# One gate moved to a later step, its mix cut into halves, the third layer four steps later

## Chip, core and metric

The program runs on one core of a Trainium2 chip. The metric is the device time of one execution in microseconds (us); lower is better. The core has a matrix engine (TensorE, PE in the profile), VectorE (DVE), ScalarE (ACT), GpSimd (POOL) and SyncE (SP), which here issues the loads from memory. The engines run side by side and meet only at semaphores. TensorE's clock has two levels, 1.2 and 2.4 GHz; the profile gives it as a share of the higher one.

## The reference

x is two sequences of 1024 tokens with 256 features, in float32. Four residual layers follow each other, and each takes its weights by an index of the sequence:

```python
x = x + layernorm(x + relu(x @ W1 + b1) @ W2 + b2) * gamma + beta          # "layer 0"
e = (gelu(x @ Wi0[t]) * (x @ Wi1[t])) @ Wo[t]                              # "layer 1": an expert ...
s = (gelu(x @ sWi0) * (x @ sWi1)) @ sWo                                    # ... and a shared part, 256 -> 1024 -> 256
w = softmax(relu(concat(e[:, 0], s[:, 0]) @ g0) @ g1)                      # two weights per sequence, from its first token
x = x + e * w0 + s * w1
x = x + x @ weight[s].T + bias[s]                                          # "layer 2", 256 -> 256
x = x + concat(gelu(x @ W1 + b1) @ W2 + b2, gelu(...) @ We[s] + be[s])     # "layer 3", 256 -> 1024 -> 256
```

## The kernel before

The 2048 tokens are four chunks of 512 columns, chunks 0 and 1 in the first sequence, 2 and 3 in the second; features lie on the 128 partitions in two blocks. Every float32 product is made of three passes of TensorE over an upper and a lower half of each operand (`product3`, lines 354, 355, 358), so each activation must be split in two: ScalarE copies the upper half, VectorE subtracts it from the whole to get the lower half. Weights are split in the same way as they arrive: SyncE loads a piece into one of four slots (`raw`), and GpSimd (for some, ScalarE) splits it (line 270 the upper half, line 273 the lower).

Layer 1 of a chunk has 16 steps, 8 of the expert and 8 of the shared part. Step s has an "up" part of 12 matmuls (gelu half and linear half, into the two banks of `up[s % 2]`) and a "down" part of 6, which lags two steps. Between them ScalarE makes the gelu (L627), VectorE multiplies by the linear half (L742), ScalarE copies the upper half (L631) and VectorE makes the lower half (L744). `acc_a` collects the expert's output, `acc_b` the shared one; the former is copied to `e_out`, whose memory is that of `x2h`.

Which engine does what in which step is written out by hand. Chunk 0's gate, mix and layer 2 run inside chunk 1's layer 1 (`layer1_second` on TensorE, the `WOVEN_L2` tables on ScalarE and VectorE). VectorE forms the gate's products (`gate_input`, L762 to L770), TensorE sums them over partitions (`gate_hidden`, L490, four short passes), VectorE applies relu (L777), TensorE gives two logits (`gate_out`, L497), VectorE and ScalarE make the softmax (L784 to L792, L646), and the mix follows on whole tiles of 1024 columns: `mix_upper` (L802 adds the expert's share, L804 gives the upper half), `mix_whole` (L809, the sum in place, then the copy of layer 2's bias, L753) and `mix_lower` (L814). Layer 2 (`layer2`, 12 matmuls) runs at step `L2_STEP = 5`; `l2_finish` (L822) adds its result, after which `x3_ready` lets chunk 1's down parts use `acc_b`. The gate's results go to the first bank of `acc_a` and of its neighbour, so the first down part of chunk 1 waits for the gate (L445), and the order on TensorE is: up 0, two down parts of chunk 0, up 1, `gate_hidden`, up 2, `gate_out`, up 3, two down parts, and from there one up and one down.

In the same stretch GpSimd splits first the 8 pieces of layer 3's weights, then its expert part, and then the 8 expert pieces of the second sequence; the split of piece j of these may start when down part j of chunk 1 has run (L337).

Of the kernel before, what the change touches and what calls it, by code (L numbers as in the profile page):

```python
# [27 lines left out]
F32 = mybir.dt.float32  # L28
# [7 lines left out]
KB = D // P  # L36
# [9 lines left out]
C3W = KB * P + D - PART  # L46
C3 = C3W + PART
LAG = 2
L2_STEP = 5
RING = LAG + 1  # L50
SLOTS = 4
NT = T // P
# [39 lines left out]
def build(nc, x, x_tok, lang, typ, subj, l0_c, l1_e, l1_s, g0, g1,  # L92
          l2_w, l2_b, l3_w, l3_we, l3_b1, l3_bo, out):
    with ExitStack() as ctx:
# [37 lines left out]
        with ExitStack() as early:  # L132
# [16 lines left out]
        up = [ps[:, 0:2, :], ps[:, 2:4, :]]  # L149
        acc_a, acc_b = ps[:, 4:6, :], ps[:, 6:8, :]  # L150
        gate_r_ps, gate_l_ps = ps[:, 1, 0:KB], ps[:, 3, 0:2]
        gate_r_ps0, gate_l_ps0 = ps[:, 4, 0:KB], ps[:, 5, 0:2]


        l0_h_ps = [ps[:, n, 0:TPB * P] for n in (0, 4, 4, 5)]
# [23 lines left out]
        gate_max, gate_dif, gate_exp, gate_sum, gate_inv, gate_w = (  # L179
            sem("gate_" + n) for n in ("max", "dif", "exp", "sum", "inv", "w"))  # L180
        x2_hi, x2_split = sem("x2_hi"), sem("x2_split")
        x2_part, x2_ready, l2_done, x3_ready = sem("x2_part"), sem("x2_ready"), sem("l2_done"), sem("x3_ready")
        bias2_ready, bias3_ready, out_ready = sem("bias2_ready"), sem("bias3_ready"), sem("out_ready")

# [166 lines left out]
        def _(pe):  # L351
# [62 lines left out]
            def l1_up(i, s, e_split):  # L414
                wh, wl = (eh, el) if s < NF else (sh, sl)
                j = s % NF

                xh, xl = (x3h, x3l) if is_chunk(i, 0) else (x1h, x1l)

                pe.wait_ge(pieces_split, e_split + (s + 1) if s < NF else Q_S + j + 1)  # L420
                if s >= 2 or is_chunk(i, 1):
                    pe.wait_ge(l1_mul, S1 * i + (s - 1))
                for half, done in enumerate((l1_gate_up, l1_lin_up)):
                    for k in range(KB):
                        lower = None
                        if s == half == 0:
                            lower = (x1_split, KB * i + (k + 1))
                            if is_chunk(i, 0):
                                pe.wait_ge(x1_hi, k + 1)
                            else:  # L430
                                pe.wait_ge(*lower)
                        at = slice((half * KB + k) * P, (half * KB + k + 1) * P)
                        mm = product3(up[s % 2][:, half], wh[:, j, at], wl[:, j, at], xh[:, k], xl[:, k],
                                      k == 0, k == KB - 1, lower if is_chunk(i, 0) else None)
                    mm.then_inc(done, 1)

            def l1_dn(i, s):
                wh, wl = (eh, el) if s < NF else (sh, sl)
                acc, j = (acc_a, s) if s < NF else (acc_b, s - NF)
                if is_chunk(i, 0) and s == 0:  # L440
                    pe.wait_ge(l0_relu, KB * 3)
                if is_chunk(i, 0) and s == NF:
                    pe.wait_ge(l0_x1, KB * 3)
                if is_chunk(i, 1) and s == 0:
                    pe.wait_ge(gate_dif, 1)  # L445
                if not is_chunk(i, 0) and s == NF:
                    pe.wait_ge(x3_ready, i)
                pe.wait_ge(l1_split, S1 * i + (s + 1))
                for m in range(KB):
                    at = slice((2 * KB + m) * P, (2 * KB + m + 1) * P)  # L450
                    mm = product3(acc[:, m], wh[:, j, at], wl[:, j, at], hh[:, slot(i, s)], hl[:, slot(i, s)],
                                  j == 0, j == NF - 1)
                mm.then_inc(l1_down, 1)
# [65 lines left out]

            def layer1_second():  # L520

                down = 0
                for s in range(S1):
                    l1_up(1, s, 0)
                    if s == 0:
                        for last in range(S1 - LAG, S1):
                            l1_dn(0, last)
                    elif s == 1:
                        gate_hidden(0)
                    elif s == 2:  # L530
                        gate_out(0)
                    else:
                        for _ in range(min(2, s - LAG + 1 - down)):
                            l1_dn(1, down)
                            down += 1
                    if s == L2_STEP:
                        layer2(0)

# [32 lines left out]
        def _(act):  # L571
# [96 lines left out]
                x3_upper(i)  # L668


            WOVEN_L2 = {2: gate_exponent, L2_STEP + 1: x3_upper}

            layer1(0)
            layer1(1)
# [10 lines left out]
        def _(dve):  # L685
# [52 lines left out]
            def layer1(i):  # L738
                for s in range(S1):
                    dve.wait_ge(l1_gelu, S1 * i + (s + 1))  # L740
                    dve.wait_ge(l1_lin_up, S1 * i + (s + 1))
                    dve.tensor_tensor(hid[:, s % 2], up[s % 2][:, 1], hid[:, s % 2], ALU.mult).then_inc(l1_mul, 1)  # L742
                    dve.wait_ge(l1_hi, S1 * i + (s + 1))
                    dve.tensor_tensor(hl[:, slot(i, s)], hid[:, s % 2], hh[:, slot(i, s)].bitcast(F32),  # L744
                                      ALU.subtract).then_inc(l1_split, 1)
                    if is_chunk(i, 0):
                        for part, c in WOVEN.get(s, []):
                            part(c)
                    if is_chunk(i, 1) and s in WOVEN_L2:
                        WOVEN_L2[s](0)  # L750

            def l2_bias(i):
                dve.tensor_copy(bias2[:], l2b[:, bass.ds(sequence(i), 1)].rearrange("p c k -> p (c k)")).then_inc(bias2_ready, 1)  # L753
# [1 line left out]
            def gate_input(i):  # L755

                dve.wait_ge(l1_down, S1 * i + S1)
                dve.wait_ge(e_saved, i + 1)
                if is_chunk(i, 0):
                    dve.wait_ge(const_landed, 16 * (3 + 2 * NB))  # L760
                at = bass.ds(i, 1)
                dve.tensor_copy(gcols[:, at, 0:KB], e_out[:, :, 0].rearrange("p (c k) -> p c k", c=1)).then_inc(gate_cols, 1)  # L762
                dve.tensor_copy(gcols[:, at, KB:2 * KB], acc_b[:, :, 0].rearrange("p (c k) -> p c k", c=1)).then_inc(gate_cols, 1)
                dve.wait_ge(gate_cols, 2 * gates(i) + 2)
                dve.tensor_copy(gate_in[:], gcols[:, bass.ds(sequence(i) * CPB, 1)].rearrange("p c k -> p (c k)")).then_inc(gate_in_ready, 1)
                dve.wait_ge(gate_in_ready, gates(i) + 1)
                dve.tensor_scalar(gate_t[:], g0s[:, 0], gate_in[:, 0:1], None, ALU.mult).then_inc(gate_part, 1)
                for k in range(1, 2 * KB):
                    dve.wait_ge(gate_part, 2 * KB * gates(i) + k)
                    dve.scalar_tensor_tensor(gate_t[:], g0s[:, k], gate_in[:, k:k + 1], gate_t[:],  # L770
                                             ALU.mult, ALU.add).then_inc(gate_part, 1)
# [5 lines left out]
                    last = dve.tensor_scalar(r_rows[:, k], hidden[:, k:k + 1].to_broadcast([P, P]), 0.0, None, ALU.max)  # L777
                last.then_inc(gate_rows, 1)

            def gate_weights(i):  # L780

                dve.wait_ge(gate_logits, gates(i) + 1)
                logits = gate_l_ps0 if is_chunk(i, 0) else gate_l_ps
                dve.tensor_reduce(g_max, logits, AX_X, ALU.max).then_inc(gate_max, 1)  # L784
                dve.wait_ge(gate_max, gates(i) + 1)
                dve.tensor_scalar(g_dif[:], logits, g_max, None, ALU.subtract).then_inc(gate_dif, 1)
                dve.wait_ge(gate_exp, gates(i) + 1)
                dve.tensor_reduce(g_sum, g_exp, AX_X, ALU.add).then_inc(gate_sum, 1)
                dve.wait_ge(gate_sum, gates(i) + 1)
# [5 lines left out]

            def mix_upper(i):
                if has_gate(i):
                    gate_weights(i)
                dve.wait_ge(l1_down, S1 * i + S1)
                dve.wait_ge(e_saved, i + 1)  # L800
                x1 = xs[:, bass.ds(i, 1)].rearrange("p c k t -> p (c k) t")
                dve.scalar_tensor_tensor(x1, e_out[:], g_w[:, 0:1], x1, ALU.mult, ALU.add).then_inc(x2_part, 1)  # L802
                dve.wait_ge(x2_part, i + 1)
                dve.scalar_tensor_tensor(x2h[:], acc_b, g_w[:, 1:2], x1, ALU.mult, ALU.add).then_inc(x2_hi, 1)  # L804

            def mix_whole(i):
                dve.wait_ge(x2_hi, i + 1)
                x1 = xs[:, bass.ds(i, 1)].rearrange("p c k t -> p (c k) t")
                dve.scalar_tensor_tensor(x1, acc_b, g_w[:, 1:2], x1, ALU.mult, ALU.add).then_inc(x2_ready, 1)  # L809
                l2_bias(i)  # L810

            def mix_lower(i):
                dve.wait_ge(x2_ready, i + 1)
                dve.tensor_tensor(x2l[:], xs[:, bass.ds(i, 1)].rearrange("p c k t -> p (c k) t"),  # L814
                                  x2h[:].bitcast(F32), ALU.subtract).then_inc(x2_split, 1)

# [23 lines left out]
            def layer3(i):  # L840
                for j in range(NF):
                    l3_low(i, j)
                    if j == LAG - 1 and has_gate(i):
                        gate_input(i)
                    if j == LAG and has_gate(i):
                        gate_relu(i)
                    if LAG < j <= LAG + 3:
# [3 lines left out]
                l3_finish(i)  # L851


            WOVEN_L2 = {0: gate_input, 1: gate_relu, 2: mix_upper, 3: mix_whole, 4: mix_lower,
                        L2_STEP: l2_finish, L2_STEP + 1: x3_lower}

            layer1(0)
            layer1(1)
# [70 lines left out]
```

## Time and profile before

| | |
|---|---|
| time, median of 3 runs (lowest, highest) | 407.49 us (406.88, 407.78) |
| profiled execution: time, span from first to last instruction | 407.24 us, 405.4 us |
| mean granted TensorE clock | 0.978 |
| TensorE matmul busy | 390.3 us (96%) |
| VectorE, ScalarE, GpSimd busy | 201.4, 173.7, 105.5 us |
| the chain of work that ended last: TensorE, VectorE | 88%, 6% |

The span is shorter than the time by what lies before the first and behind the last instruction. A matmul's row begins when it starts and its end is a model, so the spacing of starts tells the rate. The slices of the page show a TensorE clock of 6 tenths in the second slice (10 to 20 us) and in the eleventh (101 to 111 us), and 8 or more elsewhere.

### The profile page before, as it was taken

How to read it: one execution, taken by the hardware profiler on the slowest of the kernel's cores; microseconds unless marked ns; L12 is line 12 of the kernel's file. 1: busy time of each engine (PE TensorE's matmuls, PEld its weight loads, DVE VectorE, ACT ScalarE, POOL GpSimd, SP SyncE). 2: the span in 40 equal slices, each digit the busy share in tenths (PEclk: the TensorE clock that was granted, in tenths of full speed). 3: DMA queues.
4: the chain of work that ended last, by engine and by line, in shares of the span. 5: the costliest groups of instructions: out<-in, count | busy, mean ns of one | idle time of the engine just before them, and what ended most of it. 6: DMA issues, size and time to landing. Idle time of an engine off the chain costs nothing.

```text
span 405.4 us, 5028 instructions
## 1 busy us (share of the span) xinstructions
PE 390.3 (96%) x1720; PEld 319.3 (79%) x1720; DVE 201.4 (50%) x319; ACT 173.7 (43%) x259; POOL 105.5 (26%) x76
## 2 busy tenths in 40 slices
PE   7699999999698999999999999999999999999996
PEld 5478877888586888888888888888888888888885
DVE  2555776277577543426543323367543333357522
ACT  3467664452152342365433333456432333465442
POOL 0337469207989780220200000310200000000000
PEclk9689999999699999999999999999999999999999
DMA  5867332001443210000100000000100000000101
GB/s 190 279 230 240 113 93 81 24 0 48 113 122 107 65 27 1 2 1 0 53 0 0 2 0 0 2 1 2 52 0 0 0 0 0 0 0 0 52 0 52
DMA packets 10594, 19.78 MB, mean 49 GB/s; under 512 B 3792, under 2 KB 5072, under 8 KB 10576
## 3 DMA queue, kind: packets, MB, share of 16 engines
q1 hardware_dynamic: 10432, 19.02, 14.8%
q10 hardware_dynamic: 144, 0.52, 0.4%
q8 instruction: 10, 0.16, 0.2%
q14 instruction: 8, 0.07, 0.1%
HBM read 17.45 MB, written 2.10 MB: 48 GB/s over the span
## 4 chain that ended last, share of the span: by engine, by line
PE 88%; DVE 6%; SPq 2%; ACT 2%; issue 1%; DMA 1%; DVEq 0%
PE ps L354 28%; PE ps L355 28%; PE ps L358 28%; PE ps L379 2%; PE ps L395 1%; DMA raw<-l_e 1%; DVE gate_t L770 1%; SPq L225 1%; DVE hid L742 1%; PE ps L368 1%; DVE z L709 1%; ACT hh L631 1%; DVE hl L744 1%; DVE x2l L814 1%; SPq L212 1%
## 5 line engine op out<-in xcount | busy, mean ns | idle before, releaser
L742 DVE TENSOR_TENSOR hid<-ps,hid 128x512 f32<-128x512 f32 x64 | 44.1, 689 | 93.4 <-PE ps L358 84.0
L631 ACT ACTIVATE hh<-hid 128x512 fp32r<-128x512 f32 x64 | 40.4, 632 | 103.4 <-DVE hid L742 103.4
L744 DVE TENSOR_TENSOR hl<-hid,hh 128x512 fp32r<-128x512 f32 x64 | 54.2, 847 | 44.7 <-ACT hh L631 44.7
L627 ACT ACTIVATE hid<-ps 128x512 f32<-128x512 f32 x64 | 38.1, 596 | 61.0 <-PE ps L358 60.9
L827 DVE TENSOR_TENSOR hl<-hid,hh 128x512 fp32r<-128x512 f32 x32 | 23.1, 722 | 36.6 <-ACT hh L661 36.6
L354 PE MATMUL ps<-x1h,eh 128*128 128x512 f32 x96 | 38.6, 402 | 0.0
L355 PE MATMUL ps<-x1h,el 128*128 128x512 f32 x96 | 38.3, 399 | 0.0
L358 PE MATMUL ps<-x1l,eh 128*128 128x512 f32 x96 | 38.3, 399 | 0.0
L354 PE MATMUL ps<-x1h,sh 128*128 128x512 f32 x96 | 37.3, 389 | 0.0
L355 PE MATMUL ps<-x1h,sl 128*128 128x512 f32 x96 | 37.3, 389 | 0.0
L358 PE MATMUL ps<-x1l,sh 128*128 128x512 f32 x96 | 37.3, 389 | 0.0
L654 ACT ACTIVATE hid<-ps,l3b 128x512 f32<-128x512 f32 x32 | 22.0, 689 | 33.1 <-PE ps L358 33.0
L270 POOL TENSOR_TENSOR x1h<-xs,zero 128x512 fp32r<-128x512 f32 x6 | 7.1, 1186 | 81.7 <-PE ps L358 81.7
L354 PE MATMUL ps<-x3h,l3h 128*128 128x512 f32 x64 | 25.3, 396 | 0.0
L354 PE MATMUL ps<-hh,l3h 128*128 128x512 f32 x64 | 25.2, 394 | 0.0
L355 PE MATMUL ps<-hh,l3l 128*128 128x512 f32 x64 | 25.1, 392 | 0.0
L355 PE MATMUL ps<-x3h,l3l 128*128 128x512 f32 x64 | 25.1, 392 | 0.0
L358 PE MATMUL ps<-x3l,l3h 128*128 128x512 f32 x64 | 25.0, 391 | 0.0
L358 PE MATMUL ps<-hl,l3h 128*128 128x512 f32 x64 | 25.0, 391 | 0.0
L358 PE MATMUL ps<-hl,eh 128*128 128x512 f32 x64 | 24.9, 389 | 0.0
L354 PE MATMUL ps<-hh,eh 128*128 128x512 f32 x64 | 24.9, 389 | 0.0
L355 PE MATMUL ps<-hh,el 128*128 128x512 f32 x64 | 24.9, 389 | 0.0
(114 smaller groups left out, 778.0 us busy)
## 6 DMA issues: line engine op xcount, KB each, us to landing
raw<-l_e SPq DMA_DIRECT2D x16, 384.0 KB, 3.1
raw<-l_s SPq DMA_DIRECT2D x8, 384.0 KB, 3.4
z<-x_tok SPq DMA_DIRECT2D x4, 512.0 KB, 6.1
out<-xs SPq DMA_DIRECT2D x8, 256.0 KB, 2.1
raw<-l_w SPq DMA_DIRECT2D x8, 224.0 KB, 2.5
xs<-x SPq DMA_DIRECT2D x3, 512.0 KB, 5.2
xs<-x ACTq DMA_DIRECT2D x1, 512.0 KB, 3.3
g0s<-g SPq DMA_DIRECT2D x1, 512.0 KB, 4.1
```

The lines of the kernel that those rows point to most:

```text
L212: lid = sp.value_load(lang[:, b:b + 1], min_val=0, max_val=l0_c.shape[0] - 1)
L270: pool.tensor_tensor(hi, src, zero[:].to_broadcast(src.shape) if src.ndim == 2 else zero[:].unsqueeze(1).to_broadcast(src.shape), ALU.add) ...
L354: pe.matmul(to, wh, xh, start=start, stop=False)
L355: pe.matmul(to, wl, xh, start=False, stop=False)
L358: return pe.matmul(to, wh, xl, start=False, stop=stop)
L379: mm = pe.matmul(l0_a_ps[c].rearrange("p k (h d) -> p (k h) d", d=D)[:, n], h0[:, c, n * P:(n + 1) * P], l0c[0:A + 1, c // CPB, L0_W2:L0_W ...
L627: act.activation(hid[:, s % 2], up[s % 2][:, 0], ACT.Gelu_apprx_tanh).then_inc(l1_gelu, 1)
L631: act.activation(hh[:, slot(i, s)], hid[:, s % 2], ACT.Copy).then_inc(l1_hi, 1)
L654: act.activation(hid[:, j % 2], up[j % 2][:, 0], ACT.Gelu, bias=l3b1[:, j:j + 1]).then_inc(l3_gelu, 1)
L742: dve.tensor_tensor(hid[:, s % 2], up[s % 2][:, 1], hid[:, s % 2], ALU.mult).then_inc(l1_mul, 1)
L744: dve.tensor_tensor(hl[:, slot(i, s)], hid[:, s % 2], hh[:, slot(i, s)].bitcast(F32), ALU.subtract).then_inc(l1_split, 1)
L827: dve.tensor_tensor(hl[:, slot(i, S1 + j)], hid[:, j % 2], hh[:, slot(i, S1 + j)].bitcast(F32), ALU.subtract).then_inc(l3_split, 1)
```

## The change

Chunk 0's gate goes to steps 5 and 6 of chunk 1. Its two results lie in the second bank of that step's `up` tile, which TensorE writes only in the second half of the step's up part; there TensorE waits until VectorE has read them (`gate_rows`, `gate_dif`). Chunk 1's down parts follow two steps behind from the start. VectorE's share is cut up and placed in two tables, ahead of and behind the lower half (L744) of a step; the mix of chunk 0 runs in halves of 512 columns, ScalarE makes the upper halves, and layer 2 moves from step 5 to step 9.

```diff
-L2_STEP = 5
+GATE_STEP = 5
+L2_STEP = NF + 1
...
-        gate_r_ps0, gate_l_ps0 = ps[:, 4, 0:KB], ps[:, 5, 0:2]
+        gate_r_ps0, gate_l_ps0 = up[GATE_STEP % 2][:, 1, 0:KB], up[(GATE_STEP + 1) % 2][:, 1, 0:2]
...
                     mm.then_inc(done, 1)
+                    if is_chunk(i, 1) and half == 0:
+                        if s == GATE_STEP:
+                            pe.wait_ge(gate_rows, 1)
+                        if s == GATE_STEP + 1:
+                            pe.wait_ge(gate_dif, 1)
...
                 if is_chunk(i, 1) and s == 0:
-                    pe.wait_ge(gate_dif, 1)
+                    pe.wait_ge(e_saved, 1)
...
             def layer1_second():
-                down = 0
                 for s in range(S1):
+                    if s == GATE_STEP:
+                        pe.wait_ge(l1_mul, S1 + GATE_STEP - 1)
+                        gate_hidden(0)
+                    if s == GATE_STEP + 1:
+                        pe.wait_ge(l1_mul, S1 + GATE_STEP)
+                        gate_out(0)
                     l1_up(1, s, 0)
-                    if s == 0:
-                        for last in range(S1 - LAG, S1):
-                            l1_dn(0, last)
-                    elif s == 1:
-                        gate_hidden(0)
-                    elif s == 2:
-                        gate_out(0)
+                    if s < LAG:
+                        l1_dn(0, S1 - LAG + s)
                     else:
-                        for _ in range(min(2, s - LAG + 1 - down)):
-                            l1_dn(1, down)
-                            down += 1
+                        l1_dn(1, s - LAG)
                     if s == L2_STEP:
                         layer2(0)
...
-            WOVEN_L2 = {2: gate_exponent, L2_STEP + 1: x3_upper}
+            def first_x2_upper(i):
+                for k in range(KB):
+                    act.wait_ge(mix0_x2, k + 1)
+                    act.activation(x2h[:, k], xs[:, i, k], ACT.Copy).then_inc(mix0_hi, 1)
+
+            WOVEN_L2 = {GATE_STEP: gate_exponent, GATE_STEP + 2: first_x2_upper, L2_STEP + 1: x3_upper}
...
                     dve.tensor_tensor(hid[:, s % 2], up[s % 2][:, 1], hid[:, s % 2], ALU.mult).then_inc(l1_mul, 1)
+                    if is_chunk(i, 1):
+                        for part in BEFORE_LOWER.get(s, []):
+                            part(0)
                     dve.wait_ge(l1_hi, S1 * i + (s + 1))
...
-                    if is_chunk(i, 1) and s in WOVEN_L2:
-                        WOVEN_L2[s](0)
+                    if is_chunk(i, 1):
+                        for part in AFTER_LOWER.get(s, []):
+                            part(0)
...
+            def first_expert(k):
+                def part(i):
+                    dve.scalar_tensor_tensor(xs[:, i, k], e_out[:, k], g_w[:, 0:1], xs[:, i, k], ALU.mult,
+                                             ALU.add).then_inc(mix0_part, 1)
+                return part
+
+            def first_shared(k):
+                def part(i):
+                    dve.wait_ge(mix0_part, k + 1)
+                    dve.scalar_tensor_tensor(xs[:, i, k], acc_b[:, k], g_w[:, 1:2], xs[:, i, k], ALU.mult,
+                                             ALU.add).then_inc(mix0_x2, 1)
+                return part
+
+            def first_lower(k):
+                def part(i):
+                    dve.wait_ge(mix0_hi, k + 1)
+                    last = dve.tensor_tensor(x2l[:, k], xs[:, i, k], x2h[:, k].bitcast(F32), ALU.subtract)
+                    if k == KB - 1:
+                        last.then_inc(x2_split, 1)
+                return part
...
-            WOVEN_L2 = {0: gate_input, 1: gate_relu, 2: mix_upper, 3: mix_whole, 4: mix_lower,
-                        L2_STEP: l2_finish, L2_STEP + 1: x3_lower}
+            BEFORE_LOWER = {LAG: [gate_input], LAG + 1: [product_of(2)], GATE_STEP - 1: [gate_relu],
+                            GATE_STEP: [gate_shift], GATE_STEP + 1: [gate_weights], GATE_STEP + 2: [first_shared(0)],
+                            GATE_STEP + 3: [first_lower(0)]}
+            AFTER_LOWER = {LAG: [product_of(0), product_of(1)], LAG + 1: [product_of(3)],
+                           GATE_STEP + 1: [first_expert(0), first_expert(1)], GATE_STEP + 2: [first_shared(1), l2_bias],
+                           GATE_STEP + 3: [first_lower(1)], L2_STEP: [l2_finish], L2_STEP + 1: [x3_lower]}
```

`product_of(k)` is one of the gate's four products (L767, L770), which stood together in `gate_input` before; `gate_shift` is the first half of the former `gate_weights` (L784, L786). The later chunks run these parts in the same order as before.

## Rows read from the trace of the kernel before

**Rows 1.** TensorE's waits: line waited for, us in total, times, longest.

```profile
PE ps L490 <- DVE gate_t L770: 3.4, 1, 3.4
PE ps L354 <- DVE x2l L814: 1.2, 1, 1.2
```

**Rows 2.** Stretches: length, busy time of PE, PEld, DVE, ACT, POOL, then granted clock.

```profile
10.80:14.00 3.20, 0.00 (x0) 0.00 (x0) 1.28 (x8) 2.17 (x4) 1.31 (x1) 0.74 0.80 290
...
101.50:106.00 4.50, 1.12 (x6) 0.81 (x5) 4.10 (x4) 0.29 (x1) 4.20 (x4) 0.84 0.33 95
106.00:111.40 5.40, 5.40 (x15) 4.24 (x15) 1.76 (x3) 0.94 (x2) 5.04 (x5) 0.50 0.46 125
...
125.40:127.00 1.60, 0.36 (x2) 0.19 (x2) 1.60 (x2) 0.00 (x0) 1.43 (x2) 1.00 0.55 209
```

**Rows 3.** Timeline of TensorE in chunk 1: start, duration, line, operands.

```profile
93.52 0.39 PE L354 MATMUL ps<-x1h,eh 128*128 128x512 f32 x1
...
106.06 0.77 PE L354 MATMUL ps<-x1h,eh 128*128 128x512 f32 x1
...
111.33 0.52 PE L497 MATMUL ps<-g1s,r_rows 128*128 128x2 f32 x4
...
112.26 0.40 PE L358 MATMUL ps<-x1l,eh 128*128 128x512 f32 x1
...
125.22 0.39 PE L358 MATMUL ps<-hl,eh 128*128 128x512 f32 x1
126.84 0.47 PE L354 MATMUL ps<-x2h,l2h 128*128 128x512 f32 x1 [1.24 <-DVE x2l L814]
...
145.78 0.39 PE L358 MATMUL ps<-hl,eh 128*128 128x512 f32 x1
```

**Rows 4.** Timeline of TensorE around a gate's sums in chunk 3.

```profile
360.73 0.39 PE L358 MATMUL ps<-x3l,l3h 128*128 128x512 f32 x1
...
361.64 0.40 PE L355 MATMUL ps<-hh,l3l 128*128 128x512 f32 x1
```

**Rows 5.** Timeline of VectorE in chunk 1, last row in chunk 3.

```profile
96.51 0.69 DVE L742 TENSOR_TENSOR hid<-ps,hid 128x512 f32<-128x512 f32 x1 [0.99 <-PE ps L358]
...
99.16 0.97 DVE L762 COPY gcols<-e_out 128x2 f32<-128x2 f32 x1
...
101.45 3.62 DVE L770 SCALAR_TENSOR_TENSOR gate_t<-g0s,gate_in,gate_t 128x256 f32<-128x256 f32 x3
...
113.00 0.69 DVE L744 TENSOR_TENSOR hl<-hid,hh 128x512 fp32r<-128x512 f32 x1 [0.70 <-ACT hh L631]
...
115.17 1.28 DVE L802 SCALAR_TENSOR_TENSOR xs<-e_out,gm,xs 128x1024 f32<-128x1024 f32 x1
...
120.32 1.27 DVE L809 SCALAR_TENSOR_TENSOR xs<-ps,gm,xs 128x1024 f32<-128x1024 f32 x1
121.52 0.23 DVE L753 COPY bias<-l2b 128x2 f32<-128x2 f32 x1
...
123.04 1.25 DVE L744 TENSOR_TENSOR hl<-hid,hh 128x512 fp32r<-128x512 f32 x1 [0.70 <-ACT hh L631]
124.21 2.48 DVE L814 TENSOR_TENSOR x2l<-xs,x2h 128x1024 fp32r<-128x1024 f32 x1
...
358.69 1.52 DVE L770 SCALAR_TENSOR_TENSOR gate_t<-g0s,gate_in,gate_t 128x256 f32<-128x256 f32 x3
```

**Rows 6.** Timeline of GpSimd: the splits of the second sequence's expert pieces.

```profile
116.37 1.47 POOL L270 TENSOR_TENSOR eh<-raw,zero 128x768 f32 x1 [1.51 <-PE ps L358]
...
121.89 1.85 POOL L273 TENSOR_TENSOR el<-raw,eh 128x768 f32 x1 [0.17 <-POOL eh L270]
123.69 1.92 POOL L270 TENSOR_TENSOR eh<-raw,zero 128x768 f32 x1
125.78 2.62 POOL L273 TENSOR_TENSOR el<-raw,eh 128x768 f32 x1 [0.17 <-POOL eh L270]
```

**Rows 7.** Timeline of ScalarE: the table load ahead of the gate's exponent.

```profile
112.99 1.28 ACT L646 ACT_TABLE_LOAD   x1
```

More of the change, by code:

```diff
@@ L181, in build @@
         x2_hi, x2_split = sem("x2_hi"), sem("x2_split")
+        mix0_part, mix0_x2, mix0_hi = sem("mix0_part"), sem("mix0_x2"), sem("mix0_hi")
         x2_part, x2_ready, l2_done, x3_ready = sem("x2_part"), sem("x2_ready"), sem("l2_done"), sem("x3_ready")
@@ L765, in gate_input, with gate_product @@
                 dve.tensor_copy(gate_in[:], gcols[:, bass.ds(sequence(i) * CPB, 1)].rearrange("p c k -> p (c k)")).then_inc(gate_in_ready, 1)
-                dve.wait_ge(gate_in_ready, gates(i) + 1)
-                dve.tensor_scalar(gate_t[:], g0s[:, 0], gate_in[:, 0:1], None, ALU.mult).then_inc(gate_part, 1)
-                for k in range(1, 2 * KB):
+            def gate_product(i, k):
+                if k == 0:
+                    dve.wait_ge(gate_in_ready, gates(i) + 1)
+                    dve.tensor_scalar(gate_t[:], g0s[:, 0], gate_in[:, 0:1], None, ALU.mult).then_inc(gate_part, 1)
+                else:
                     dve.wait_ge(gate_part, 2 * KB * gates(i) + k)
@@ L778, in gate_relu, with gate_shift @@
                 last.then_inc(gate_rows, 1)
-            def gate_weights(i):
+            def gate_shift(i):
                 dve.wait_ge(gate_logits, gates(i) + 1)
@@ L786, in gate_weights @@
                 dve.tensor_scalar(g_dif[:], logits, g_max, None, ALU.subtract).then_inc(gate_dif, 1)
+            def gate_weights(i):
                 dve.wait_ge(gate_exp, gates(i) + 1)
@@ L797, in mix_upper @@
                 if has_gate(i):
+                    gate_shift(i)
                     gate_weights(i)
@@ L802, in mix_upper @@
                 dve.scalar_tensor_tensor(x1, e_out[:], g_w[:, 0:1], x1, ALU.mult, ALU.add).then_inc(x2_part, 1)
-                dve.wait_ge(x2_part, i + 1)
+                dve.wait_ge(x2_part, i)
                 dve.scalar_tensor_tensor(x2h[:], acc_b, g_w[:, 1:2], x1, ALU.mult, ALU.add).then_inc(x2_hi, 1)
             def mix_whole(i):
-                dve.wait_ge(x2_hi, i + 1)
+                dve.wait_ge(x2_hi, i)
                 x1 = xs[:, bass.ds(i, 1)].rearrange("p c k t -> p (c k) t")
@@ L812, in mix_lower @@
             def mix_lower(i):
-                dve.wait_ge(x2_ready, i + 1)
+                dve.wait_ge(x2_ready, i)
                 dve.tensor_tensor(x2l[:], xs[:, bass.ds(i, 1)].rearrange("p c k t -> p (c k) t"),
@@ L844, in layer3 @@
                         gate_input(i)
+                        for k in range(2 * KB):
+                            gate_product(i, k)
                     if j == LAG and has_gate(i):
@@ L851, in layer3, with product_of @@
                 l3_finish(i)
-            WOVEN_L2 = {0: gate_input, 1: gate_relu, 2: mix_upper, 3: mix_whole, 4: mix_lower,
-                        L2_STEP: l2_finish, L2_STEP + 1: x3_lower}
+            def product_of(k):
+                return lambda i: gate_product(i, k)
+            def first_expert(k):
[22 more added lines that the diff above has]
+                           GATE_STEP + 3: [first_lower(1)], L2_STEP: [l2_finish], L2_STEP + 1: [x3_lower]}
             layer1(0)
```

## The prediction

> **What bounds the kernel now.** I read first the busy shares: TensorE works through 96% of the span, so time can only be won where TensorE stands still or runs slowly. The list of TensorE's waits then names two places in the stretch that the change touches: 3.4 us for the gate's products, and 1.2 us for the last lower half of the mix, ahead of layer 2 [rows 1]. The table of stretches adds a third loss: after the first wait the granted clock falls, and from 106.0 to 111.4 us it is 0.50, the 1.2 GHz level, while TensorE has no gap; the wait of 1.2 us left it at 1.00 [rows 2]. Last, the timeline gives the sum. Between the starts at 112.26 and 125.22 lie 57 matmuls at full clock, 0.2274 us each [rows 3]. From the start of up 0 at 93.52 to the end of down 7 (start 145.78 plus 0.23, so 146.0) are 52.5 us. In it are 180 matmuls of ups and downs 0 to 9 and 12 of layer 2, which need 192 x 0.2274 = 43.7, and two gate parts. Undisturbed, a gate part costs little: in chunk 3 two matmul spacings with the gate's sums inside take 0.91 us, so 0.46 for the part [rows 4]. 52.5 - 43.7 - 0.9 = 7.9 us are lost in the stretch. That is the most that this change can win.
>
> **The change, part by part.** *TensorE's order.* Ups 0 to 9, ten down parts and both gate parts must run before layer 2: 93.52 + 180 x 0.2274 + 0.92 = 135.4 if nothing waits. The waits for `l1_mul` ahead of the gate parts are those that the ups of these steps have anyway: nothing. `e_saved` for chunk 0 was raised long before: nothing.
>
> *The wait for the products.* They are now spread over steps 2 and 3. Up 2 ends near 104.4; the multiply starts 0.26 later (up 0 ends at 96.25, the multiply starts at 96.51) and takes 0.69, so VectorE is free at 105.4. Copies and products took from 99.16 to 105.07, 5.9 us, under the same GpSimd work [rows 5]. Between them now stand the lower halves of steps 2 and 3 (1.25 each) and a multiply (0.7): 114.5, less some 0.4 where the multiply runs while GpSimd would have blocked VectorE anyway. TensorE reaches `gate_hidden` at 93.52 + 90 x 0.2274 = 114.0. I take a wait of 0.3 us, between 0 and 1.5. Queued behind it is all of TensorE's work.
>
> *The waits in the middle of ups 5 and 6.* `gate_hidden` ends near 114.8, relu needs 0.5 and a few tenths of signalling, so 115.5; the second half of up 5 is due at 116.1. The logits come near 119.3, maximum and difference are done at 119.9, and the second half of up 6 is due at 120.6. Half an up part covers both: nothing, and some tenths each if VectorE is later. The waiting relu holds back lower half 4, and the difference lower half 5, by about a microsecond; the downs that need them come six microseconds later. The exponent's table load and the load back (1.28 each [rows 7]) and 0.2 for itself move gelu 6 to 121.8 and multiply 6 to 122.5, 0.3 late: hidden on TensorE.
>
> *VectorE against GpSimd.* Here the row speaks against the change. Lower half 4 of step 4 takes 1.25 us from 123.04, against 0.69 at 113.00: it ends 0.55 after GpSimd's 121.89 instruction, which ends at 123.74. The next VectorE instruction, the lower half of the mix, asks at once and waits through GpSimd's following instruction, to 125.61, and ends 1.08 later, at 126.69; GpSimd's next one then takes 2.62 instead of 1.85 [rows 5, 6]. So the two take turns, one whole instruction each. The products show the same for the scalar-tensor-tensor with both tensors in SBUF, 3.62 for three against 1.52 with GpSimd at rest, and the copy of two bias values also waits for GpSimd (121.52 to 121.75). Multiplies and `first_shared`, which read PSUM, don't (1.27 at 120.32, with GpSimd busy up to 121.72) [rows 5, 6].
>
> The Trainium skill states this as a rule ("SBUF — State Buffer", Who interferes with whom): a VectorE instruction with two SBUF inputs contends with a GpSimd one that reads SBUF, and whoever comes second is blocked for the whole instruction. The trace agrees, with the 2.48 us of L814; by this rule the halved mix pays a GpSimd instruction per half, and without it the sum below would end 6 us lower.
>
> Will GpSimd be busy? Before, it had to wait 1.51 us for down 0 ahead of its first expert piece. Now downs 0 to 2 are done by 113.9, so its 16 instructions start when layer 3's weights are split (114.9 before; I take 115.2) and have backlog past 139. Alone they take 1.47 and 1.85 alternately [rows 6].
>
> From multiply 6, VectorE has eight such instructions in a row up to the release of layer 2: lower half 6, two `first_expert`, lower half 7, the bias copy, `first_lower` 0, lower half 8, `first_lower` 1. Multiply 6 ends at 123.15 and the softmax takes 0.65. GpSimd's ends, with 0.55 - 0.15 added for each VectorE turn, are 124.06, 126.31, 128.18, 130.43, 132.30, 134.32, 136.19, 138.44, one each 2.05 us; each VectorE instruction ends 0.55 after one of them (the expert half is taken as a lower half: alone it is some 0.75, between the products' 0.5 for 256 columns and 1.28 for 1024 [rows 5]). The others fall between: multiply 7 at 128.8, `first_shared` at 129.5 and 131.0, multiply 8 at 133.1, behind ScalarE's upper halves, which wait for `first_shared` 1 and hold back gelu 8. So `x2l` is whole at 139.0, and layer 2 starts near 139.2 instead of 135.7: a wait of 3.5 us. One GpSimd turn less or more is 2 us. Multiply 7 at 129.4 is ahead of up 9 (131.6): nothing.
>
> *The clock.* 3.4 us of idleness lowered it here, and 3.2 at 10.8 did so too (0.74 in that stretch); 1.2 did not [rows 1, 2]. A wait of 3.5 is nearest to the former. I price it as in this kernel: the 12 matmuls from 106.06 to 111.33 took 5.27 us instead of 2.73, 2.55 lost [rows 3]. Bounds: nothing, and 3.1 if all of 105.2 to 111.4 is at half rate.
>
> *Behind layer 2.* `l2_finish`, two halves of 0.75 by the estimate above, ends some 1.7 us after layer 2, and up 10 takes 12 x 0.2274 = 2.7: `x3_ready` is in time for down 8; without that cover it would cost those 1.7. ScalarE's copy of `acc_a` now waits for layer 2 and stands ahead of gelu 10, which is due 1.4 us later; if it takes what VectorE needs for such a tile (1.28 [rows 5]), it is hidden, and a few tenths late gelu 10 would still find up 11 waiting for multiply 9 alone. SyncE's loads and GpSimd's splits of expert pieces come a little earlier; they aren't needed before chunk 2.
>
> *Sum.* 7.9 - 0.3 - 3.5 - 2.55 = 1.55, 1.6 us won. The profiled execution took 407.24 us (span 405.4 and 1.84 around it), 0.25 under the median; applied to the median of 407.49 this gives 405.9.
>
> **Rivals.** *Wait, but no lower clock.* The wait as above, perhaps one turn shorter, and the clock stays: 7.9 - 0.3 - 3.5 = 4.1 won, 403.4, with one turn less 401.6 or so. For it: 1.2 us of idleness left the clock alone. Against: both idle stretches over 3 us lowered it.
> *No wait at all.* VectorE's halves fit into its gaps: 7.6 won, 399.9. For it: VectorE is only half busy over the span. Against: it needs GpSimd out of the way, which the rows show only where GpSimd has nothing to do.
> *One more turn, slower than before.* Lower half 6 asks at about 123.9, and GpSimd's instruction ends at 124.06: if GpSimd is 0.3 us earlier, VectorE waits a whole further instruction and everything behind it with it. Then the wait is 5.5 us, and 7.6 - 5.5 - 2.55 to 3.1 gives 0.5 to 1.0 lost: 408.0 to 408.5. It decides once layer 2 starts later than 140.7.
> *Nothing gained by the gate's place.* Products, relu or difference so late that TensorE stands two or three microseconds at `gate_hidden` or in the middle of an up part and the clock falls there as before; what is left is near 407. The margins of 0.6 us speak for it a little, the reads from PSUM, which don't wait for GpSimd, against it.
>
> **How the numbers follow.** My forecast has 0.55: a wait of 3.0 to 4.6 us ahead of layer 2 with a lost clock of 2.0 to 3.1, so 2.6 won to 0.1 lost, 404.9 to 407.6. Wait without lower clock 0.17, no wait 0.08, one more turn 0.15, nothing gained 0.05. The range from 401.6 to 408.3 holds the forecast, the second case with its shorter wait, and most of the extra turn; it leaves out no wait at all and the worst of the last ones, about 0.15. 0.2%, 0.8 us, is about what this measurement can tell from no change. Faster by more: 0.42 of my 0.55, and the cases at 403 and 400, 0.25, and a little of the last: 0.68. Within it: 0.13, half of the last case and some of the extra turn: 0.19. Slower: 0.13.
>
> **What would show it.** In the trace after: no wait of TensorE at L490 above 0.5 us, and no clock of 0.50 between the gate's parts; GpSimd without a gap from 93 to past 139; each `first_expert` and `first_lower` near 2 us long instead of 0.7; the largest wait of TensorE at the first matmul on `x2h`, released by `x2l`, near 3.5 us; a clock of 0.50 behind it. I am wrong if the expert halves take 0.75 under a busy GpSimd, if GpSimd stands still there, or if the clock stays after such a wait.

## The result and the profile after

| | kernel before | changed kernel |
|---|---|---|
| time, median | 407.38 us | 405.45 us (404.91 to 406.49, 6 runs) |
| ratio of the times | | 0.9938, 95% interval 0.9922 to 0.9955 |
| profiled execution: time, span | 407.24, 405.4 us | 405.46, 403.7 us |
| start of up 0 to start of up 10 in chunk 1 | 52.5 us | 50.1 us |

By the ratio the changed kernel is faster by 0.6%, 2.5 us of 407.4; the two medians lie 1.9 us apart. Measured again beside the experiments, the ratio was 0.9954 (0.9935 to 0.9972). The last line of the table is the stretch that the change touches: both kernels have then run ups 0 to 9, the downs to 7, the gate and layer 2, and nothing else. It is 2.4 us shorter. The rest of the span is 0.7 us longer in this execution; 0.6 of it lies before up 0, and over all kernels of this study that rest varies between executions by more (352.4 to 356.1 us), so the stretch, and not the span, is what to compare.

The list of TensorE's waits. The gate's line, 3.4 us in [rows 1], is gone from it, and the mix's last lower half has its place. The second line is a wait in layer 0, ahead of the stretch; it was 3.9 us before and is between 1.2 and 4.4 in the runs below.

```profile
PE ps L356 <- DVE x2l L898: 3.4, 1, 3.4
PE ps L381 <- ACT h L580: 1.2, 2, 0.7
```

TensorE's timeline in chunk 1, which answers to [rows 3]: up 0, the gate's sums, then the end of down 7, layer 2, and the first matmul of up 10.

```profile
94.12 0.39 PE L356 MATMUL ps<-x1h,eh 128*128 128x512 f32 x1
...
114.29 0.39 PE L360 MATMUL ps<-hl,eh 128*128 128x512 f32 x1
114.76 0.58 PE L497 MATMUL ps<-ones,gate_t 128*128 128x1 f32 x4
...
136.00 0.39 PE L360 MATMUL ps<-hl,eh 128*128 128x512 f32 x1
139.82 0.76 PE L356 MATMUL ps<-x2h,l2h 128*128 128x512 f32 x1 [3.44 <-DVE x2l L898]
140.38 0.63 PE L357 MATMUL ps<-x2h,l2l 128*128 128x512 f32 x1
...
142.94 0.47 PE L357 MATMUL ps<-x2h,l2l 128*128 128x512 f32 x1
143.25 0.39 PE L360 MATMUL ps<-x2l,l2h 128*128 128x512 f32 x1
...
144.18 0.39 PE L356 MATMUL ps<-x1h,sh 128*128 128x512 f32 x1
```

The gate's sums start 0.24 us after the matmul in front of them is through (114.29 + 0.23 = 114.52). Layer 2 would be due at 136.23 and starts at 139.82, 3.6 us late. Its first matmuls follow each other at 0.43 us, the later ones at 0.23: it takes 144.18 - 139.82 = 4.36 us, 1.63 more than 12 x 0.2274. The stretches give the clock to it (columns as in [rows 2]):

```profile
135.00:140.00 5.00, 1.56 (x8) 1.01 (x7) 5.00 (x4) 0.38 (x1) 4.83 (x4) 0.97 0.20 52
140.00:146.00 6.00, 6.00 (x20) 4.79 (x21) 2.38 (x4) 1.90 (x3) 5.67 (x4) 0.74 0.20 46
```

VectorE is busy for the whole time in which TensorE waits. Its timeline, with what answers to [rows 5], from multiply 6 to the release of layer 2:

```profile
123.13 0.69 DVE L752 TENSOR_TENSOR hid<-ps,hid 128x512 f32<-128x512 f32 x1 [1.71 <-ACT hid L632]
...
124.12 0.46 DVE L813 TENSOR_SCALAR gm<-gm 128x2 f32<-128x2 f32 x1
124.61 0.69 DVE L757 TENSOR_TENSOR hl<-hid,hh 128x512 fp32r<-128x512 f32 x1
125.22 4.21 DVE L884 SCALAR_TENSOR_TENSOR xs<-e_out,gm,xs 128x512 f32<-128x512 f32 x2
129.36 0.68 DVE L752 TENSOR_TENSOR hid<-ps,hid 128x512 f32<-128x512 f32 x1
129.96 0.73 DVE L891 SCALAR_TENSOR_TENSOR xs<-ps,gm,xs 128x512 f32<-128x512 f32 x1
130.74 0.96 DVE L757 TENSOR_TENSOR hl<-hid,hh 128x512 fp32r<-128x512 f32 x1
...
133.54 0.69 DVE L752 TENSOR_TENSOR hid<-ps,hid 128x512 f32<-128x512 f32 x1 [0.49 <-ACT hid L632]
134.15 1.45 DVE L898 TENSOR_TENSOR x2l<-xs,x2h 128x512 fp32r<-128x512 f32 x1
135.52 1.95 DVE L757 TENSOR_TENSOR hl<-hid,hh 128x512 fp32r<-128x512 f32 x1
137.39 2.28 DVE L898 TENSOR_TENSOR x2l<-xs,x2h 128x512 fp32r<-128x512 f32 x1
```

And GpSimd beside it, which answers to [rows 6] and has no gap longer than 0.2 us from 93.3 to 146.8:

```profile
123.09 1.46 POOL L272 TENSOR_TENSOR eh<-raw,zero 128x768 f32 x1
124.71 2.30 POOL L275 TENSOR_TENSOR el<-raw,eh 128x768 f32 x1 [0.17 <-POOL eh L272]
126.97 1.91 POOL L272 TENSOR_TENSOR eh<-raw,zero 128x768 f32 x1
...
135.00 1.92 POOL L272 TENSOR_TENSOR eh<-raw,zero 128x768 f32 x1
137.09 2.04 POOL L275 TENSOR_TENSOR el<-raw,eh 128x768 f32 x1 [0.17 <-POOL eh L272]
```

The two expert halves take 4.21 us, where they take 1.41 with GpSimd at rest (gpsimd_held, below). Lower half 8 and the mix's last lower half end 0.55 us after a GpSimd instruction each: at 137.47 after 136.92, at 139.67 after 139.13. The halves of `first_shared`, which read PSUM, take 0.73 with GpSimd busy. So the engines do not meet at semaphores alone: no semaphore stands between these instructions of VectorE and GpSimd, and still one waits for the other.

### The profile page after: what moved, and what is told of

It reads as the page before. It is cut to its first block, busy times and chain, and to the rows that moved or that the text cites. A ratio compares the mean times of both kernels' runs of the same rounds, so it can differ in the third digit from the quotient of the medians.

```text
span 403.7 us, 5033 instructions
## 1 busy us (share of the span) xinstructions
PE 392.4 (97%) x1720; PEld 319.9 (79%) x1720; DVE 204.1 (51%) x321; ACT 175.0 (43%) x261; POOL 104.5 (26%) x76
## 4 chain that ended last, share of the span: by engine, by line
PE 89%; DVE 5%; ACT 2%; issue 2%; SPq 1%; DMA 1%; DVEq 0%; ACTq 0%
PE ps L356 28%; PE ps L357 28%; PE ps L360 28%; PE ps L381 3%; PE ps L370 2%; DVE hid L752 1%; PE ps L397 1%; DVE xs L884 1%; DVE x2l L898 1%; DVE hl L757 1%; DVE z L719 1%; SPq L214 1%; DMA l0c<-l_c 1%; ACT hh L636 0%; DVE stats L709 0%
## 5 line engine op out<-in xcount | busy, mean ns | idle before, releaser
L757 DVE TENSOR_TENSOR hl<-hid,hh 128x512 fp32r<-128x512 f32 x64 | 56.1, 876 | 40.1 <-ACT hh L636 40.0
L849 DVE TENSOR_TENSOR hl<-hid,hh 128x512 fp32r<-128x512 f32 x32 | 23.1, 722 | 36.6 <-ACT hh L666 36.6
L356 PE MATMUL ps<-x1h,eh 128*128 128x512 f32 x96 | 37.6, 391 | 0.0
L360 PE MATMUL ps<-x1l,eh 128*128 128x512 f32 x96 | 37.4, 389 | 0.0
L357 PE MATMUL ps<-x1h,el 128*128 128x512 f32 x96 | 37.3, 389 | 0.0
```

The costliest lines, as they stand in the source:

```text
L356: pe.matmul(to, wh, xh, start=start, stop=False)
L357: pe.matmul(to, wl, xh, start=False, stop=False)
L360: return pe.matmul(to, wh, xl, start=False, stop=stop)
L849: dve.tensor_tensor(hl[:, slot(i, S1 + j)], hid[:, j % 2], hh[:, slot(i, S1 + j)].bitcast(F32), ALU.subtract).then_inc(l3_split, 1)
```

## The experiments

All are the changed kernel with one edit, but for the one on the kernel before. The stretch is that of the table above. It and the wait are read from one profiled execution of each run; the ratio is over 5 to 12 executions.

| run | ratio to the kernel before | 95% interval | stretch, us | wait ahead of layer 2, us |
|---|---|---|---|---|
| changed kernel, first measurement | 0.9938 | 0.9922 to 0.9955 | 50.1 | 3.4 |
| changed_again | 0.9954 | 0.9935 to 0.9972 | 48.5 | 3.4 |
| gpsimd_held | 0.9788 | 0.9764 to 0.9813 | 44.9 | none |
| lower8_last | 0.9834 | 0.9812 to 0.9856 | 46.3 | 1.2 |
| mix_whole | 0.9806 | 0.9787 to 0.9825 | 45.3 | 0.2 |
| wait_filled | 0.9896 | 0.9875 to 0.9917 | 48.6 | 0.3, the rest filled |
| extra_turn | 0.9940 | 0.9918 to 0.9962 | 51.1 | 3.5 |
| extra_turn_256 | 0.9987 | 0.9971 to 1.0002 | 52.6 | 5.0 |
| upper_on_vector | 0.9984 | 0.9966 to 1.0001 | 52.0 | 4.6 |
| before_held (kernel before) | 0.9945 | 0.9927 to 0.9964 | 49.7 | none |
| held_and_whole | 0.9797 | 0.9776 to 0.9817 | 44.8 | none |

The theory: layer 2 waits because each VectorE instruction with two operands in SBUF (and each copy from SBUF) between multiply 6 and the last lower half lets a whole GpSimd instruction go first. The main rival: VectorE and ScalarE simply have more serial work in these steps.

**GpSimd out of the way.**

```diff
+            pool.wait_ge(l2_done, 1)
             split_pieces(Q_E1, NF, eh, el, C1, n, freed=...)
```

> GpSimd's splits of the second sequence's expert pieces start only when layer 2 of chunk 0 is done. Theory (turns with GpSimd): VectorE's chain from multiply 6 to the last first_lower runs at its own durations, x2l is whole near 134, TensorE (ready at 136.2 on the time line of the changed kernel) doesn't wait and its clock stays; 3.6 + 1.6 = 5.2 us less than the changed kernel, 400.2. Rival (VectorE's and ScalarE's own serial work, more instructions than before, makes x2l late): the wait of 3.4 us stays, 405.4.

Ratio 0.9788: 6 to 7 us less than the changed kernel by its two ratios, where 5.2 were expected. The stretch is 5.2 and 3.6 us shorter than in the two profiles of the changed kernel; what makes up the rest isn't shown. VectorE's instructions are the same in number and order, at their own durations, and GpSimd starts behind layer 2:

```profile
124.56 1.41 DVE L885 SCALAR_TENSOR_TENSOR xs<-e_out,gm,xs 128x512 f32<-128x512 f32 x2
...
131.02 0.68 DVE L899 TENSOR_TENSOR x2l<-xs,x2h 128x512 fp32r<-128x512 f32 x1
131.80 0.69 DVE L758 TENSOR_TENSOR hl<-hid,hh 128x512 fp32r<-128x512 f32 x1
132.41 0.68 DVE L899 TENSOR_TENSOR x2l<-xs,x2h 128x512 fp32r<-128x512 f32 x1
```

```profile
135.58 0.39 PE L357 MATMUL ps<-x2h,l2h 128*128 128x512 f32 x1
```

```profile
138.91 1.47 POOL L272 TENSOR_TENSOR eh<-raw,zero 128x768 f32 x1 [23.77 <-PE ps L361]
```

`x2l` is whole at 133.1, 2.5 us ahead of layer 2. The rival falls: the same work of VectorE and ScalarE is early enough once GpSimd stands still. The edit also holds back the loads whose slots GpSimd would free (DMA share 0.01 from 126 to 136 us, against 0.25 in the changed kernel); but the changed kernel's last lower half took its 2.28 us while no load ran (DMA share 0.00 from 137.5 to 139.7), so the loads are not what VectorE waits for. The stretch of 44.9 is within 0.3 us of 192 x 0.2274 + 0.92 = 44.6.

**One turn less.**

```diff
-                            GATE_STEP + 3: [first_lower(0)]}
+                            GATE_STEP + 3: [first_lower(0), first_lower(1)]}
...
-                           GATE_STEP + 3: [first_lower(1)], L2_STEP: [l2_finish], L2_STEP + 1: [x3_lower]}
+                           L2_STEP: [l2_finish], L2_STEP + 1: [x3_lower]}
```

> Both first_lower stand ahead of lower half 8, which nobody needs soon. Theory (turns): one GpSimd instruction less between multiply 8 and the release of layer 2, so x2l is whole 2.1 us earlier, the wait falls from 3.4 to 1.3 us and the clock stays as it did after 1.2 us: 3.7 us less than the changed kernel, 401.7; 403.3 if the clock falls all the same. Rival (own work): earlier by lower half 8's own 0.69, 404.7.

Ratio 0.9834, 4 to 5 us less than the changed kernel, where the theory had 3.7 and the rival 0.7. The wait is 2.2 us shorter, as the theory had it. Lower half 8 now stands behind, and TensorE waits 1.23 us at full clock:

```profile
133.26 3.31 DVE L898 TENSOR_TENSOR x2l<-xs,x2h 128x512 fp32r<-128x512 f32 x2
136.49 2.33 DVE L757 TENSOR_TENSOR hl<-hid,hh 128x512 fp32r<-128x512 f32 x1
```

```profile
136.71 0.47 PE L356 MATMUL ps<-x2h,l2h 128*128 128x512 f32 x1 [1.23 <-DVE x2l L898]
```

**The halves undone.**

```diff
+                dve.scalar_tensor_tensor(xs[:, i], e_out[:], g_w[:, 0:1], xs[:, i], ALU.mult, ALU.add).then_inc(mix0_part, 1)
...
-                            GATE_STEP: [gate_shift], GATE_STEP + 1: [gate_weights], GATE_STEP + 2: [first_shared(0)],
-                            GATE_STEP + 3: [first_lower(0)]}
+                            GATE_STEP: [gate_shift], GATE_STEP + 1: [gate_weights], GATE_STEP + 2: [whole_shared],
+                            GATE_STEP + 3: [whole_lower]}
...
-                           GATE_STEP + 1: [first_expert(0), first_expert(1)], GATE_STEP + 2: [first_shared(1), l2_bias],
-                           GATE_STEP + 3: [first_lower(1)], L2_STEP: [l2_finish], L2_STEP + 1: [x3_lower]}
+                           GATE_STEP + 1: [whole_expert], GATE_STEP + 2: [l2_bias],
+                           L2_STEP: [l2_finish], L2_STEP + 1: [x3_lower]}
```

> The mix in the same steps as in the changed kernel, but on whole tiles of 1024 columns: one expert, one shared, one upper, one lower instruction. Theory (turns): two turns fewer in the mix, x2l whole near 136.5, a wait of some tenths, clock stays: 4.8 us less than the changed kernel, 400.6. Rival (own work): only the fixed costs of three instructions less, 0.6 us, 404.8; or slower, if the halves were what made the mix fit between VectorE's other instructions.

Ratio 0.9806, 5 to 6 us less than the changed kernel, where the theory had 4.8 and the rival 0.6. So the mix in its new place need not cost this time. But it isn't the halved expert share that does. The whole share waits for one GpSimd instruction and takes 2.87 us, where two halves take 4.21; lower half 7 behind it then waits too, 2.18 us instead of 0.96, and ends 37.9 us after the start of up 0 (at 94.00 here), no earlier than in the changed kernel (37.6). What is won lies behind multiply 8. There one whole lower half stands ahead of layer 2, where the changed kernel has a half, lower half 8 and the other half. `x2l` is whole 42.3 us after the start of up 0, against 45.6 in the changed kernel and 43.3 in lower8_last (up 0 at 93.23). Of the 3.3 us, 2.2 are thus the place of lower half 8, and 1.1 the two halves instead of one whole. The rest of what the stretch is shorter than in the changed kernel's first profile, 1.5 us, is the clock: layer 2 takes 2.82 us here (136.44 to 139.26).

```profile
125.10 2.87 DVE L904 SCALAR_TENSOR_TENSOR xs<-e_out,gm,xs 128x1024 f32<-128x1024 f32 x1
...
129.69 2.18 DVE L756 TENSOR_TENSOR hl<-hid,hh 128x512 fp32r<-128x512 f32 x1
...
133.73 2.56 DVE L912 TENSOR_TENSOR x2l<-xs,x2h 128x1024 fp32r<-128x1024 f32 x1
```

**The wait filled, for the clock alone.**

```diff
                     if s == L2_STEP:
+                        pe.wait_ge(l1_mul, S1 + s)
+                        for _ in range(14):
+                            pe.matmul(up[(s + 1) % 2][:, 0], sh[:, 0, 0:P], x1h[:, 0], start=True, stop=True)
                         layer2(0)
```

> 14 matmuls on data at hand, into a bank that the next up part starts anew, stand ahead of layer 2 and fill 3.2 us of its wait; nothing else changes. Theory: the clock stays at full and layer 2 takes 2.73 instead of 4.36 us: 1.6 us less than the changed kernel, 403.8. Rival (the slow first matmuls of layer 2 have another cause than the idleness): 405.4.

Layer 2 starts as late as in the changed kernel, 45.8 us after the start of up 0 against 45.7, but runs at full clock, 142.38 to 145.22: 2.84 us for the 4.36 of the changed kernel's first profile. By itself this profile shows little, as the changed kernel's second one (next run) keeps the clock without the filling. The ratio tells more: 0.9896 against 0.9938 and 0.9954, 1.7 and 2.4 us less over the executions, with intervals that don't meet. Filling the idle time thus brings about what the lowered clock was taken to cost, which speaks for the idleness as the cause of layer 2's slow start.

```profile
138.74 3.33 PE L544 MATMUL ps<-x1h,sh 128*128 128x512 f32 x14
142.38 0.47 PE L356 MATMUL ps<-x2h,l2h 128*128 128x512 f32 x1 [0.30 <-DVE x2l L901]
...
145.22 0.39 PE L356 MATMUL ps<-x1h,sh 128*128 128x512 f32 x1
```

**The changed kernel again.**

> The changed kernel as it is, beside the others on one chip: every theory expects a ratio near 0.994 to the kernel before and a wait of 3.4 us ahead of layer 2. It is the mark against which the next two are read.

The ratio is as expected. Its profiled execution has the same wait and keeps the clock, against my forecast: layer 2 goes at 0.23 us from its second matmul on, and the stretch is 48.5 us. A clock that stays after such a wait was one of the prediction's own signs of being wrong.

```profile
138.67 0.47 PE L356 MATMUL ps<-x2h,l2h 128*128 128x512 f32 x1 [3.42 <-DVE x2l L898]
138.98 0.39 PE L357 MATMUL ps<-x2h,l2l 128*128 128x512 f32 x1
139.21 0.40 PE L360 MATMUL ps<-x2l,l2h 128*128 128x512 f32 x1
```

**One turn more, first try.**

```diff
+            def one_turn(i):
+                dve.wait_ge(ones_ready, 1)
+                dve.tensor_tensor(gm[:, 3:4], ones[:], ones[:], ALU.mult)
...
-                           GATE_STEP + 3: [first_lower(1)], L2_STEP:
+                           GATE_STEP + 3: [one_turn, first_lower(1)], L2_STEP:
```

> One more VectorE instruction between lower half 8 and first_lower 1: a product of one column with two operands in SBUF, into an unused column. Theory (turns): it waits for a GpSimd instruction, and first_lower 1 for one more, so x2l comes some 1.5 us later (2.0 if the longer GpSimd instruction falls there) and layer 2 with it; 1.5 us more than the changed kernel. Rival (VectorE's own work): its own 0.1 us, the same time.

A miss for the theory as I put it: the ratio is that of the changed kernel. The added instruction does wait, 1.75 us, but `first_lower` 1 goes through right behind it, without a GpSimd instruction between:

```profile
137.81 1.75 DVE L906 TENSOR_TENSOR gm<-ones 128x1 f32<-128x1 f32 x1
139.49 0.68 DVE L898 TENSOR_TENSOR x2l<-xs,x2h 128x512 fp32r<-128x512 f32 x1
```

**One turn more, with 256 columns.** The same place, `dve.tensor_tensor(gate_t[:], g0s[:, 0], g0s[:, 1], ALU.mult)` instead.

> As in extra_turn, but the added instruction between lower half 8 and first_lower 1 has 256 columns (a product of two columns blocks of g0s into gate_t, which is free by then). Theory, mended: an instruction of one column is over before GpSimd's next one is issued, so the next VectorE instruction goes through with it; one of 256 columns is not, and first_lower 1 waits for a GpSimd instruction more. x2l 1.6 us later than in the changed kernel, the wait ahead of layer 2 near 5.0 us, and 1.6 us more time (up to 2.4 with the clock). Rival (a further instruction costs only its own time): the wait grows by 0.5 us at most.

Ratio 0.9987, 0.4% or 1.7 us above the mean of the two measurements of the changed kernel, and a wait of 5.0 us. With 256 columns the next instruction does lose its turn. That it was the length of the added instruction that let the other pass is an inference from these two runs; in the changed kernel lower half 6 passes in the same way behind the two columns of L813.

```profile
137.19 2.02 DVE L905 TENSOR_TENSOR gate_t<-g0s 128x256 f32<-128x256 f32 x1
139.13 1.95 DVE L898 TENSOR_TENSOR x2l<-xs,x2h 128x512 fp32r<-128x512 f32 x1
```

**ScalarE out of the chain.**

```diff
+                    dve.scalar_tensor_tensor(x2h[:, k], acc_b[:, k], g_w[:, 1:2], xs[:, i, k], ALU.mult,
+                                             ALU.add).then_inc(mix0_hi, 1)
...
-                            GATE_STEP: [gate_shift], GATE_STEP + 1: [gate_weights], GATE_STEP + 2: [first_shared(0)],
+                            GATE_STEP: [gate_shift], GATE_STEP + 1: [gate_weights], GATE_STEP + 2: [first_upper(0), first_shared(0)],
...
-                           GATE_STEP + 1: [first_expert(0), first_expert(1)], GATE_STEP + 2: [first_shared(1), l2_bias],
+                           GATE_STEP + 1: [first_expert(0), first_expert(1)], GATE_STEP + 2: [first_upper(1), first_shared(1), l2_bias],
```

> The two upper halves of the mix are made by VectorE from PSUM in place of ScalarE, so gelu 8 and multiply 8 no longer wait behind them. Theory (turns): multiply 8 isn't what counts, the order of turns is; two more instructions of 0.73 from PSUM make lower half 7 miss its turn, x2l comes 1.3 us later, 1.3 us more than the changed kernel. Rival (ScalarE's place in the chain makes x2l late): multiply 8 comes earlier and x2l by about a microsecond too, 1 us less, and 1 to 2 more if the clock stays.

Slower than the changed kernel by some 1.5 us (0.9984 against 0.9938 and 0.9954), with a wait of 4.6 us: lower half 7 misses its turn and takes 1.84 us instead of 0.96. Gelu 8 is earlier, but multiply 8 is not: with two more instructions of VectorE ahead it starts 40.6 us after the start of up 0, against 39.4 in the changed kernel. So the run shows that taking ScalarE out in this way doesn't help, and not what an earlier multiply 8 would do. In the changed kernel multiply 8 waits 0.49 us for ScalarE.

**The kernel before, with GpSimd held.** The same line as in gpsimd_held.

> The kernel before, with GpSimd's splits of the second sequence's expert pieces held until layer 2 of chunk 0 is done. Theory (turns): its wait of 1.2 us ahead of layer 2 goes, the wait of 3.4 us for the gate's products, made beside the splits of layer 3's weights, and the lowered clock behind it stay: ratio 0.997 to the kernel before. Rival (holding GpSimd back helps in any order of the work): 5 us or more, ratio 0.988.

Between the two figures, and nearer to the theory's: 0.9945, with an interval that leaves out both. The wait ahead of layer 2 is gone and the gate's stays, as expected. In this profile a further microsecond is the clock's: it falls later and for fewer matmuls than in [rows 3], from 106.25 to 109.58 only.

```profile
104.80 0.58 PE L491 MATMUL ps<-ones,gate_t 128*128 128x1 f32 x4 [3.39 <-DVE gate_t L771]
...
106.02 0.40 PE L355 MATMUL ps<-x1h,eh 128*128 128x512 f32 x1
106.25 0.55 PE L356 MATMUL ps<-x1h,el 128*128 128x512 f32 x1
106.59 0.63 PE L359 MATMUL ps<-x1l,eh 128*128 128x512 f32 x1
```

**Held, and whole tiles.** Both edits together.

> GpSimd's splits held until layer 2 and the mix on whole tiles, together. Theory: with GpSimd out of the way nothing waits ahead of layer 2 already, so whole tiles bring nothing further: the ratio of gpsimd_held, 0.979. Rival (halves cost on their own, by their number): 0.6 us less, 0.977.

Ratio 0.9797, stretch 44.8: no difference from gpsimd_held (0.9788, intervals overlap). Halves cost only where GpSimd takes its turns between them. gpsimd_held, mix_whole and the two together are the fastest of all, at 399.7 to 400.5 us.

## Why the prediction came out as it did

*What there was to win.* 7.9 us were taken for the stretch. The experiments in which nothing waits come to 44.8 and 44.9 us, 7.6 and 7.7 below the 52.5 of before: borne out to 0.3. But the 52.5 is one execution of the kernel before. In before_held the 12 matmuls behind the same wait took 4.34 us instead of 5.27, so in other executions there may be about a microsecond less to win.

*The gate.* The wait for the products was taken as 0.3 and is 0.24. The waits in the middle of ups 5 and 6 cost nothing, as forecast: TensorE has no gap there. The rival in which the gate's new place gains nothing is out.

*The turns.* The changed kernel is 0.6 us later from up 0 on; with that shift the forecast had the second expert half end at 129.3 (measured 129.43), lower half 7 at 131.6 (131.70), and `x2l` whole at 139.6 (139.67). The wait was taken as 3.5 and is 3.6 to the next start. One turn was counted wrongly without harm: lower half 6 was to wait for GpSimd, but takes its own 0.69 us at 124.61. The two-column instruction L813 ahead of it, which the forecast had in the softmax's 0.65 us, had waited for the same GpSimd instruction, to 124.58, and both went through behind it. gpsimd_held shows that GpSimd makes the wait, lower8_last and extra_turn_256 that one turn is worth 2.2 us less or 1.7 more. mix_whole and lower8_last together show where it is made: behind multiply 8, by lower half 8 and by the halved lower part, and not by the halved expert share, although the prediction has the halved mix pay a GpSimd instruction for each half. The rule of the Trainium skill ("SBUF — State Buffer", Who interferes with whom) would have this cost vanish with GpSimd, and it does: 6 to 7 us by the ratios, the clock's share in it. What I had not seen is that a VectorE instruction of one column takes no turn from the next (extra_turn).

*The clock.* This term missed in size: 2.55 us were taken from the one fall of before, and layer 2 lost 1.63 in the changed kernel's first profile and 0.1 in the second, with the same wait of 3.4 us; extra_turn lost 2.5 after 3.5 us (140.31 to 145.56 against 2.73). It differs between executions, within my bounds of 0 and 3.1, and I priced it as if it always fell alike. With 1.63 for it the sum gives 2.4 us won in the stretch, which is what the first profile has; with 0.1 it gives 4.0, which is what the second has. Both lie outside the 2.0 to 3.1 that my main case asked for, so that the time of 405.45 us still came out near 405.9 is in part luck. What makes the clock fall in one execution and not in another stays open, and so does its share in the gain by the ratios, 2.5 and 1.9 us instead of 1.6. The rival with the wait but no lower clock, 4.1 won, is what one execution did: it took 402.75 us, where the median of the 12 in that measurement is 405.69.

*The other rivals.* No wait at all, 399.9, is not what the changed kernel does, but what it does with GpSimd held: 399.7. The further turn, 408.0 to 408.5, did not occur by itself; put in by hand it gave 407.6.

## What to carry to other kernels

Before cutting a VectorE instruction with two SBUF operands into parts, look at what GpSimd does in that stretch: each part may wait for a whole GpSimd instruction. Operands in PSUM and a GpSimd that started later avoided this here. How much a cut costs depends on what follows: here the two halves of the last instruction ahead of layer 2 cost 1.1 us, while those of the expert share cost nothing, since what came behind them waited for GpSimd anyway. Between the last product and whoever waits for it, put nothing that can come later (here one lower half, 2.2 us of wait and 4 to 5 us by the ratios). A list of turns from the neighbour's own durations predicted this chain to a few tenths; the cost of the lowered clock behind the wait could only be given as a range.

## What the runs showed of the hardware that was not expected

The same idleness of TensorE, 3.42 and 3.44 us, left the granted clock at 1.00 in one execution (138.67 to 141.50 us of changed_again) and lowered it to 0.50 in another (139.8 to 143.0 of the changed kernel's first profile). In before_held, after 3.39 us, TensorE had run at 1.00 again from 104.80 to 106.25 us when the clock fell to 0.51.

In the changed kernel's profile the clock column reads 1.00 from 20 to 24 us, though the first chunk's up part begins at the slow rate: its matmuls start at 22.72, 23.14 and 23.57 us, 0.43 apart. There the spacing of starts was the surer sign.

A two-column `tensor_scalar` of the softmax (L813) took 0.46 us beside GpSimd's work, against 0.23 with GpSimd held: small instructions on SBUF waited as well.
